# New state of a gated graph layer as z h - (z - 1) n, its parts spread over three engines

### What does this kernel compute?

```python
h = relu(layernorm(x))
# convolution branch, along the nodes
c  = relu(bn1(conv1x1(h)))
xc = relu(bn2(conv17(c)) + h)
# message branch
s = h @ w_se.T + b_se
A = exp(-squared_distance(s, s)) * adj
nm = A @ relu(h @ w_msg.T + b_msg)
# gated cell
gi = concat(xc, nm) @ w_ih.T + b_ih
gh = h @ w_hh.T + b_hh
r = sigmoid(gi_r + gh_r)
z = sigmoid(gi_z + gh_z)
n = tanh(gi_n + r * gh_n)
out = x + (1 - z) * n + z * h
```

### What does the change do?

Before, a half's state was n + 0.5 (t + 1)(h - n) with t the tanh behind the gate z: three VectorE operations after n. After, ScalarE makes z = 0.5 t + 0.5 right behind that tanh; GpSimd multiplies z and h into the third gate slot, once z is there and the first new-gate operation has read that slot; VectorE makes v = (z - 1) n and then z h - v. GpSimd's two products stand at the end of its step, ahead of the next group's inverse standard deviation.

```diff
@@ gpsimd
+            def state_part(h_before, gb, h):
+                pool.wait_ge(z_ready, 2 * gb + h + 1)
+                pool.wait_ge(m_ready, 2 * gb + h + 1)
+                pool.tensor_tensor(gate[:, h, 2], gate[:, h, 1], h_before[:, h * HALF:(h + 1) * HALF],
+                                   ALU.mult).then_inc(zh_ready, 1)
...
+                if back:
+                    state_part(hT[1 - par], gb, 0)
+                    state_part(hT[1 - par], gb, 1)
             steps(pool, step)
@@ scalar, gate_sigmoid
                 act.activation(gate[:, h, k], gate_bank[use][:], ACT.Tanh, scale=0.5,
                                bias=rz_bias[:, k:k + 1]).then_inc(rz_ready, 1)
+                if k == 1:
+                    act.wait_ge(rz_ready, 4 * gb + 2 * h + 2)
+                    act.activation(gate[:, h, 1], gate[:, h, 1], ACT.Copy, bias=0.5, scale=0.5).then_inc(z_ready, 1)
@@ scalar, step, before hT is written
-                    wait(act, d_ready, 2 * (g - 1))
+                    wait(act, zh_ready, 2 * (g - 1))
@@ vector
-            def blend(h_before, gb, h):
-                n, z, d = (gate[:, h, k] for k in range(3))
+            def blend(gb, h):
+                n, z, zh = (gate[:, h, k] for k in range(3))
                 dve.wait_ge(n_ready, 2 * gb + h + 1)
-                dve.tensor_tensor(d, h_before[:, h * HALF:(h + 1) * HALF], n, ALU.subtract).then_inc(d_ready, 1)
-                dve.wait_ge(rz_ready, 4 * gb + 2 * h + 2)
-                dve.wait_ge(d_ready, 2 * gb + h + 1)
-                dve.scalar_tensor_tensor(d, z, 1.0, d, ALU.add, ALU.mult).then_inc(e_ready, 1)
-                dve.wait_ge(e_ready, 2 * gb + h + 1)
-                dve.scalar_tensor_tensor(z, d, 0.5, n, ALU.mult, ALU.add).then_inc(u_ready, 1)
+                dve.wait_ge(z_ready, 2 * gb + h + 1)
+                dve.scalar_tensor_tensor(n, z, 1.0, n, ALU.subtract, ALU.mult).then_inc(v_ready, 1)
+                dve.wait_ge(zh_ready, 2 * gb + h + 1)
+                dve.wait_ge(v_ready, 2 * gb + h + 1)
+                dve.tensor_tensor(z, zh, n, ALU.subtract).then_inc(u_ready, 1)
```

More of the change, by code:

```diff
@@ L197, in build @@
         n_ready = sem("n_ready")
+        z_ready = sem("z_ready")
         nm_hi_ready = sem("nm_hi_ready")
@@ L215, in build @@
         q_ready = sem("q_ready")
-        d_ready = sem("d_ready")
-        e_ready = sem("e_ready")
+        v_ready = sem("v_ready")
         u_ready = sem("u_ready")
@@ L224, in build @@
         q_res = sem("q_res")
+        zh_ready = sem("zh_ready")
         diff_ready = sem("diff_ready")
@@ L915, in step @@
                 if back and not second:
-                    blend(hT[par], gb - 1, 1)
+                    blend(gb - 1, 1)
                     gathered_lo(gb)
@@ L979, in step @@
                 if back:
-                    blend(hT[1 - par], gb, 0)
+                    blend(gb, 0)
                 if front:
@@ L986, in step @@
                 if not front:
-                    blend(hT[1 - par], gb, 1)
+                    blend(gb, 1)
                     finish(slot(groups // 2 - 1, 1), gb, 0)
```

### What does the profiler show before the change?

How to read it: one execution, slowest core, us unless ns; L and a number is a source line. 1 busy time by engine, 2 the same in 40 slices (tenths; PEclk the granted TensorE clock), 3 DMA queues, 4 the chain that set the end, 5 groups by cost and what they waited for, 6 DMA issues and landing times.

```text
span 351.8 us, 6309 instructions
## 1 busy us (share of the span) xinstructions
PE 320.8 (91%) x2077; PEld 286.3 (81%) x2077; DVE 256.6 (73%) x552; ACT 154.9 (44%) x289; POOL 117.6 (33%) x92
## 2 busy tenths in 40 slices
PE   0475599999999999999999999999999999999992
PEld 0374599789987799789988899889988999789981
DVE  2669995798479866898379857898489847484344
ACT  1245714662355504752356505742457325560240
POOL 2209035620536033710635051710644052603200
PEclk9998699999999999999999999999999999999998
DMA  6733101040402122040303021031103020002002
GB/s 209 216 91 85 37 10 51 1 121 1 121 0 92 32 61 61 2 119 30 90 0 95 25 61 58 5 114 31 30 0 119 0 60 0 1 0 61 0 0 60
DMA packets 29031, 18.90 MB, mean 54 GB/s; under 512 B 3155, under 2 KB 28886, under 8 KB 28886
## 3 DMA queue, kind: packets, MB, share of 16 engines
q1 hardware_dynamic: 27718, 18.62, 17.9%
q10 hardware_dynamic: 1296, 0.07, 0.3%
HBM read 14.49 MB, written 4.19 MB: 53 GB/s over the span
## 4 chain that ended last, share of the span: by engine, by line
PE 68%; DVE 16%; issue 6%; ACT 4%; DMA 2%; ACTq 2%; DVEq 1%
PE conv_bank L1007 41%; PE gate_bank L1007 9%; PE front_bank L1094 5%; PE front_bank L1136 4%; PE front_bank L1007 2%; DMA bn<-in_L_gnn_bn_m 2%; DVE edge L854 2%; PE gate_bank L1174 2%; PE front_bank L1125 2%; ACT leaf_hi L571 2%; DVE scratch L885 2%; PE front_bank L1077 2%; DVE leaf_lo L686 1%; DVE stats L758 1%; DVE scratch L882 1%
## 5 line engine op out<-in xcount | busy, mean ns | idle before, releaser
L1007 PE MATMUL conv_bank<-leaf_hi,filt_hi 128*128 128x256 f32 x320 | 95.0, 297 | 5.2 <-DVE leaf_lo L686 4.2
L1007 PE MATMUL conv_bank<-leaf_lo,filt_hi 128*128 128x256 f32 x320 | 91.9, 287 | 0.0
L1007 PE MATMUL conv_bank<-leaf_hi,filt_lo 128*128 128x256 f32 x320 | 91.7, 287 | 0.0
L1007 PEld LDWEIGHTS conv_bank<-leaf_hi,filt_hi 128*128 128x128 f32 x320 | 61.2, 191 | 8.1 <-issue 6.4
L453 POOL TENSOR_TENSOR scratch<-hT,scratch 128x512 f32<-128x512 f32 x16 | 24.5, 1560 | 117.3 <-DVE scratch L797 117.3
L1007 PEld LDWEIGHTS conv_bank<-leaf_lo,filt_hi 128*128 128x128 f32 x320 | 61.1, 191 | 0.0
L1007 PEld LDWEIGHTS conv_bank<-leaf_hi,filt_lo 128*128 128x128 f32 x320 | 61.0, 190 | 0.0
L788 DVE SCALAR_TENSOR_TENSOR hT_lo<-front_bank,hT_hi 128x512 fp32r<-128x512 f32 x16 | 11.0, 690 | 35.4 <-ACT hT_hi L607 35.4
L537 ACT ACTIVATE scratch<-scratch,ih_bias 128x512 f32<-128x512 f32 x16 | 11.6, 725 | 42.1 <-DVE scratch L885 42.1
L1136 PE MATMUL front_bank<-edge,msg 128*128 128x256 f32 x128 | 28.9, 379 | 0.0
L468 POOL TENSOR_TENSOR sect<-Xe,sect 128x544 f32<-128x544 f32 x8 | 10.9, 1356 | 51.2 <-ACT sect L634 51.2
(11 more groups left out here) (157 smaller groups left out, 784.4 us busy)
## 6 DMA issues: line engine op xcount, KB each, us to landing
adj_sb<-in_adj SPq DMA_DIRECT2D x32, 256.0 KB, 2.9
x_ring<-in_x SPq DMA_DIRECT2D x8, 512.0 KB, 3.9
out<-x_ring SPq DMA_DIRECT2D x16, 256.0 KB, 2.3
scratch<-in_L_gnn_conv_w SPq DMA_DIRECT2D x1, 1088.0 KB, 7.4
edge<-in_L_gnn_w_ih SPq DMA_DIRECT2D x1, 384.0 KB, 7.8
edge<-in_L_gnn_w_hh SPq DMA_DIRECT2D x1, 192.0 KB, 5.7
edge<-in_L_gnn_conv_w ACTq DMA_DIRECT2D x1, 64.0 KB, 3.3
edge<-in_L_gnn_w_msg SPq DMA_DIRECT2D x1, 64.0 KB
```

What stands on the lines that cost most here:

```text
L1007: last = pe.matmul(out_ap, lhs, rhs, start=start and n == 0, stop=stop and n == len(terms) - 1)
```

### What were the times without the change?

| what | value |
|---|---|
| median of 3 runs | 354.23 us (353.98 to 354.73) |
| profiled execution, its own time | 353.83 us |
| its span in the trace | 351.8 us |
| TensorE busy | 320.8 us (91%) |
| VectorE busy | 256.6 us (73%) |
| ScalarE busy | 154.9 us (44%) |
| GpSimd busy | 117.6 us (33%) |
| granted TensorE clock, mean | 0.982 |
| steps' first convolution product starts, by the chain of waits | 81.90, 121.24, 160.09, 199.21, 238.07, 276.90, 315.54 us |
| GpSimd, L453, 128x512, mean | 1560 ns |
| GpSimd, L468, 128x544, mean | 1356 ns |

### What did the forecast say?

TensorE was taken to set the pace until the last step, where the blend operations lie in the chain. Sum: 354.2 - 0.75 (end) + 0.1 (contention at the end) - 0.4 (middle) = 353.2 us; range 352.2 to 354.5.

### Did it help?

The kernel now needs 0.66% less time.

The changed kernel takes 352.17 us (median of 10 runs, 351.64 to 353.50) against 354.52 us (10 runs, 353.98 to 355.43). The ratio is 0.9934 with a 95% interval of 0.9922 to 0.9947: 2.3 us faster, between 1.9 and 2.8 us. The forecast was 1.0 us, and the time lies just under the forecast range.

The account below looks back on a forecast made before the run.

Parts of the forecast that it names:

- The closing chain: At the end, behind the last tanh: one of three blend operations goes, saving 0.75 us, replacements hidden; contention may take 0.1 us.
- The price of the two products: Ahead of TensorE's release: contention from GpSimd's products costs VectorE about 0.3 us each, 0.6 us against 0.7 us saved.
- The middle: At four step boundaries: a gain of only 0 to 0.2 us each, 0.4 us together.
- a near tie: At the boundary near 238 us: gather ends at 237.98, VectorE's last new-gate operation at 238.01, so less than 1.8 us is likely.
- a ceiling of 1.8 us: In the middle steps: about 1.8 us in all can be won, from step lengths of 38.83 and 38.64 against 38.85 to 39.34 us.
- The other side: Four to six steps: 0.9 us contention per product, release 0.4 us later per step, end gains nothing, 356 us; chance slower 0.09.

### Why was the prediction right in direction and wrong in size?

The main cause of the 2.3 us: the new form takes one 0.69 us operation from VectorE's path to the release of TensorE's next convolution, and one from the closing chain (0.72 us). At six step boundaries, where TensorE goes from the gather (a step's last products, of edge weights and messages) to the next convolution, the distance between the two fell by 1.33 us together. About 0.9 us of that is the operation, after GpSimd's interference has eaten most of it, and about 0.4 us are two pauses of VectorE that went away. With the new form in half 0 alone the distances shrank by 1.52 us and the end by nothing. With it in half 1 alone the end shrank by 0.72 us, and the distances by 0.39 us, nearly all at the one boundary where a pause of 0.36 us went away.

- **The closing chain: right.** The prediction counted one blend operation with its gap, 0.75 us, and ScalarE's and GpSimd's replacements as hidden. Measured: 0.72 us, with the product over 0.19 us before the first blend operation starts. The 0.1 us it charged for contention there did not occur, because only an operation that reads PSUM ran beside the product.

- **The price of the two products: right in sum, wrong in each.** The prediction charged 0.3 us to each product, 0.6 us a step ahead of the release. In fact the product of half 0 cost 0.58 us (VectorE's leaf subtraction beside it, which makes a low part of the convolution's operand from two SBUF inputs, went from 1.00 to 1.58 us) and that of half 1 nothing (it ran beside an operation with a PSUM input, 0.69 us in both kernels). The 0.3 us came from a pair of 0.69 and 0.99 us, but there an earlier GpSimd operation (298.17 to 299.53 us) was still running when VectorE's started at 299.10 us, and VectorE's ended 0.56 us after it: a wait until the other's end, and not a slowing by a fixed amount. The net saving per step was 0.73 less 0.58, or 0.15 us; the prediction had 0.1 us.

- **The middle: this step failed.** The prediction gave 0 to 0.2 us at each of four boundaries, 0.4 us together. Measured: 0.14, 0.49, 0.15, 0.25, 0.17 and 0.13 us at six, 1.33 us together. The net 0.15 us counted at every boundary that VectorE set, also at 82 and 277 us, where the chain before the change showed TensorE alone. That makes 0.9 us. About 0.4 us more came at 121 and 199 us, where VectorE had paused for 1.15 and 0.90 us between the starts of two operations that are otherwise 0.79 us apart. The changed kernel has no such pause there. Both pauses are also gone with the new form in half 1 alone and in half 0 alone, and both are there (1.14 and 0.90 us) in the old kernel with one GpSimd product added, where VectorE's program is the old one. So they belong to VectorE's old program and not to the path over half 0 alone; what makes them was not tried. That they would go could not be read from the trace of the kernel before.

- **The reading behind it: a near tie that was none.** The prediction held the gather's end (237.98 us) against VectorE's (238.01 us) and saw 0.03 us of slack. Matmuls are pipelined and their ends modelled, so their starts have to be compared. The last gather product started at 237.61 us, the first convolution product 0.46 us later and the second 0.68 us later. With VectorE early (GpSimd's product of half 0 moved beside operations that read PSUM) these are 0.03 and 0.34 us. So TensorE lost 0.35 us at that boundary by the second product (0.43 us by the first alone, which overstates it), and 2.3 us at all seven, where the prediction had set a ceiling of 1.8 us. That ceiling came from the lengths of the steps, and the starts behind it were off: the chain of waits gave 276.90 and 315.54 us for products that started at 276.74 and 315.19 us, so the last two steps took 38.67 and 38.45 us, not 38.83 and 38.64 us. The kernel with the moved product won back the 2.3 us.

- **The other side: not met, but real.** The prediction's case for slower wanted 0.9 us of interference per product, and a release 0.4 us later per step. These do not fit: two products at 0.9 us, less the 0.7 us saved, are 1.1 us, and one is 0.2 us. Measured was 0.58 us for one product and nothing for the other, below the 0.73 us saved. With one such product added to the old kernel and nothing taken away it took 358.08 us against 354.26 us.

The rule for this interference stands in the Trainium skill, "SBUF — State Buffer", section "Who interferes with whom": a VectorE instruction with two inputs in SBUF contends with a GpSimd instruction that reads SBUF, while one with at most one SBUF input, outside the 2-port perf modes, does not. By the section "Summary: rules for kernel authors" of the same page, the second of the two to issue is blocked until the first finishes. The traces agree in 0.69 us against 0.69 us for the operation with a PSUM input and 1.00 against 1.58 us for the leaf subtraction with two SBUF inputs.

### What carries over to other kernels?

When work moves from VectorE to GpSimd, look up which VectorE operations will run beside it: beside a GpSimd product of this size, an operation with two SBUF inputs waited until the product ended, and one with a PSUM input lost nothing, so the start of the GpSimd operation should be put beside the latter (here some 0.8 to 1.1 us, for a buffer of 2 KB per partition). Judge whether TensorE waits at a boundary by the distances between the starts of its products, over the first two behind the boundary, and not by the modelled end of the last one ahead of it. A net saving on VectorE (here 0.15 us per step) counts at every boundary that VectorE sets, even where the chain of waits names TensorE alone.

### What did the runs show that was not expected?

VectorE's tiny operations show the same wait for GpSimd's subtractions, in the kernel before and in the changed one. From the timeline of the kernel before, VectorE:

```profile
107.05 1.43 DVE L763 TENSOR_TENSOR spread<-stats 128x8 f32<-128x8 f32 x1
...
108.40 0.16 DVE L764 TENSOR_TENSOR mean<-stats 128x8 f32<-128x8 f32 x1
108.49 1.50 DVE L765 TENSOR_TENSOR veps<-stats 128x8 f32<-128x8 f32 x1
```

GpSimd beside it:

```profile
106.89 1.55 POOL L476 TENSOR_TENSOR diff<-sect 128x816 f32<-128x816 f32 x1 [0.22 <-POOL sect L469]
...
108.40 1.56 POOL L478 TENSOR_TENSOR diff<-sect 128x804 f32<-128x804 f32 x1
```

Operations on eight elements per partition take 1.43 and 1.50 us, and end within 0.04 us of GpSimd's, at 108.48 and 109.99 us against 108.44 and 109.96 us. The one that falls between takes 0.16 us. These two waits cost VectorE about 2.6 us in this step, and 2.5 to 2.6 us in each of the other steps from 68 us on.

The wait also works the other way. GpSimd's inverse standard deviation takes 1.65 us as a rule, and 2.42 us in the old kernel with one GpSimd product added per step, where it started at 235.25 us while the leaf subtraction held VectorE until 236.16 us. It ends at 237.67 us, 1.51 us after that.

But not every GpSimd operation holds VectorE up for its whole length. In the changed kernel that inverse standard deviation ran from 237.85 to 239.50 us, and the first blend operation, which has two SBUF inputs, started at 238.06 us and took its usual 0.69 us. The same happens in all six such steps:

```profile
237.85 1.65 POOL L449 TENSOR_TENSOR rstd<-veps,neg_half 128x8 f32<-128x8 f32 x1
...
238.06 0.69 DVE L907 SCALAR_TENSOR_TENSOR scratch<-scratch 128x512 f32<-128x512 f32 x1 [0.79 <-ACT scratch L552]
```

The Trainium skill, "SBUF — State Buffer", section "Summary: rules for kernel authors", has the second of the two blocked until the first finishes. For this operation, long for its eight elements, the measurement does not bear that out; that it has read its inputs early and then no longer stands in VectorE's way is a guess that no run here tested.
